# Attention loop written out straight, with its softmax two batches ahead and its projections up to three steps ahead

## The edit

The hardware loop is gone: all 67 steps (64 and the lag of three) are written out, so each is scheduled by its own number. Scores, softmax and exponentials of a batch are placed two steps ahead of its output instead of one, and the score mask three ahead instead of two. A group's four parts start at step 4g-7 (`first(g)`) instead of 4g-4; group 1 starts before step 0, and group 2 at step 2. Splitting q by heads, the statistics of x and its normalisation are spread over several steps. VectorE takes the low parts of q and k behind the residual, the logits and the statistics of its step, not ahead of them. For the first group k is made before q and in `ps_p` instead of `ps_g`, and TensorE no longer waits there for VectorE's padding of k and v (`init_dve` 2 instead of 3); a copy of the v bias moves from VectorE to ScalarE.

```diff
--- before.py
+++ after.py
@@ -215,21 +215,20 @@
         def schedule(eng, step):
-            for r in range(4):
+            for r in range(B + LAGS):
                 step(0, r)
-            with eng.Fori(0, (NGROUP - 2) // 2) as k:
-                for r in range(4, 12):
-                    step(k, r)
-            for r in range(4, 8 + LAGS):
-                step((NGROUP - 2) // 2, r)
-
-        def has_next(k, r):
-
-            return not isint(k) or 8 * k + r < B - 4
-
-        def ahead(k, r):
-
-            return not isint(k) or 8 * k + r < B - 8
+
+        def first(g):
+
+            return -1 if g == 1 else 2 if g == 2 else 4 * g - 7
+
+        def at(r, lag):
+
+            return [4 * g for g in range(1, NGROUP) if first(g) + lag == r]
+
+        def before_scores(r, lag):
+
+            return [r + lag] if r % 4 == (-lag) % 4 and 4 <= r + lag < B else []
...
@@ -305,8 +307,12 @@
                     sp.dma_start(out[bass.ds(row, S), :], x1[:, b]).then_inc(x1_out[b], 16)
                     sp.wait_ge(xn2_done, cnt(k, r - 2))
                     sp.dma_start(xn_rows[bass.ds(row, S), 0:D], xn2[:, b]).then_inc(xn2_out[b], 16)
-                if r % 4 == 3 and has_next(k, r):
-                    shift_v(k, r + 4)
+                for base in at(r, 4):
+                    shift_v(k, base)
+                for base in before_scores(r, 3):
+                    load_x(k, base)
+                for base in at(r, 2):
+                    load_c(k, base)
                 if valid(k, r, 1):
                     b = (r - 1) % 2
                     sp.wait_ge(wp_done, cnt(k, r - 1))
...
@@ -376,18 +382,21 @@
                 pool.tensor_tensor(wp_s[:, b, 1], wp_raw[:, b], wp_s[:, b, 0], ALU.subtract).then_inc(wp_done, 1)
             rstd_in(0, 0)
+            split_c(0, 0)
             low_part(0, 0, 0)
             rstd_in(0, 4)
-            split_c(0, 0)
-            low_part(0, 0, 3)
             pool.wait_ge(init_act, 2)
             pool.tensor_scalar(gx_s[:, :], gtanh[:, 0:1], 1.0 / WA, None, ALU.mult)
+            low_part(0, 0, 3)
             pool.wait_ge(bias_sum, 1)
             pool.tensor_scalar(gbo[:, :], gbo[:, :], gtanh[:, 0:1], None, ALU.mult).then_inc(init_pool, 1)
             pool.wait_ge(init_pool, 3)
             add_xb(0, 0)
+            low_part(0, 4, 0)
             def step(k, r):
+                for base in at(r, -1):
+                    rstd_in(k, base)
                 if valid(k, r, 2):
                     pool.wait_ge(st2_done, cnt(k, r - 2, 2))
                     pool.tensor_tensor(var_e2[:, :], mv2[:, 1:2], eps_t[:, 0:1], ALU.add).then_inc(var2_done, 1)
...
@@ -399,20 +408,19 @@
                     pool.tensor_tensor(mr2[:, :], mv2[:, 0:1], rstd2[:, :], ALU.mult).then_inc(mr2_done, 1)
                     pool.wait_ge(mr2_done, cnt(k, r - 2))
                     pool.tensor_tensor(shift2[:, :], zrow[:, 0:1], mr2[:, :], ALU.subtract).then_inc(shift2_done, 1)
-                if has_next(k, r):
-                    if r % 4 == 0:
-                        split_c(k, r + 4)
-                    if r % 4 == 2:
-
-                        if not isint(k) or r >= 4:
-                            pool.wait_ge(x1_done, cnt(k, r - 3))
-                        add_xb(k, r + 4)
-                if r % 4 in (0, 3) and has_next(k, r):
-                    low_part(k, r + 4, r % 4)
-                if r % 4 == 1 and ahead(k, r):
-                    rstd_in(k, r + 7)
+                for base in at(r, 3):
+                    low_part(k, base, 3)
+                for base in at(r, 0):
+                    low_part(k, base, 0)
+                for base in at(r, 1):
+                    split_c(k, base)
                 if valid(k, r, 0):
                     low_piece(k, r)
+                for base in before_scores(r, 4):
+
+                    if r >= 1:
+                        pool.wait_ge(x1_done, cnt(k, r - 1))
+                    add_xb(k, base)
             schedule(pool, step)
...
@@ -451,21 +459,23 @@
                     i.then_inc(q_hi, 1)
                 if part == 2:
                     act.wait_ge(k_ps, gcnt(k, r))
-                    act.activation(kT[:, g, 0, :, :, KPAD:KS], ps_g[:, :, :].rearrange("p c (b s) -> p c b s", b=GB), ACT.Copy).then_inc(k_hi, 1)
+                    src = ps_g if r >= 4 else ps_p
+                    act.activation(kT[:, g, 0, :, :, KPAD:KS], src[:, :, :].rearrange("p c (b s) -> p c b s", b=GB), ACT.Copy).then_inc(k_hi, 1)
                 if part == 3:
                     act.wait_ge(v_ps, gcnt(k, r))
...
@@ -490,19 +500,25 @@
                 act.wait_ge(wp_step, cnt(k, r))
                 act.activation(wp_s[:, b, 0], wp_raw[:, b], ACT.Copy).then_inc(wp_hi, 1)
-            norm_out(0, 0)
+            norm_out(0, 0, range(GB))
             act.wait_ge(weights_in, 16 * 3)
             act.activation(w_hl[:, :, 0], w_raw[:, :], ACT.Copy, scale=WA).then_inc(init_act, 1)
+            ctx_hi(0, 0)
             prep(0, 0, 0)
-            ctx_hi(0, 0)
             act.wait_ge(bias_in, 16 * 7)
+            act.activation(bv_rep[:, :, :], bv_p[:, :].unsqueeze(2).to_broadcast([P, 2, P]), ACT.Copy)
             act.activation(gtanh[:, :], gates[:, :], ACT.Tanh).then_inc(init_act, 1)
+            prep(0, 0, 2)
             prep(0, 0, 1)
-            prep(0, 0, 2)
             prep(0, 0, 3)
-            norm_out(0, 4)
+            norm_out(0, 4, range(GB))
+            weights(0, 0)
+            prep(0, 4, 0)
+            weights(0, 1)
             def step(k, r):
+                for base in at(r, 0):
+                    norm_out(k, base, (2, 3))
                 if valid(k, r, 0):
                     for h in range(2):
                         act.wait_ge(pT_ps, cnt(k, r, 2) - 1 + h)
...
@@ -518,18 +534,18 @@
                     act.activation(x2T[:, :, :], ps_m[:, D:2 * D].rearrange("p (c n) -> p c n", c=DC), ACT.Copy).then_inc(x2T_done, 1)
                 if valid(k, r, 2):
                     norm2(k, r - 2)
-                if r % 4 == 0 and has_next(k, r):
-                    ctx_hi(k, r + 4)
-                if valid(k, r, -1):
-                    weights(k, r + 1)
-                if has_next(k, r):
-                    prep(k, r + 4, r % 4)
-                    if r % 4 == 3 and ahead(k, r):
-                        norm_out(k, r + 5)
+                for base in at(r, 1):
+                    ctx_hi(k, base)
+                if valid(k, r, -2):
+                    weights(k, r + 2)
+                for part in (3, 2, 1, 0):
+                    for base in at(r, part):
+                        prep(k, base, part)
+                for base in at(r, -1):
+                    norm_out(k, base, (0, 1))
                 if valid(k, r, 0):
                     high_piece(k, r)
-            weights(0, 0)
             schedule(act, step)
...
@@ -539,9 +555,9 @@
                 g = (r // 4) % 2
                 if part == 0:
                     pe.wait_ge(xn_done, gcnt(k, r))
-                    if not isint(k) or r >= 4:
+                    if r >= 4:
                         pe.wait_ge(v_hi, gcnt(k, r - 4))
-                        pe.wait_ge(v_lo, gcnt(k, r - 4))
...
@@ -554,19 +570,25 @@
                     else:
                         pe.wait_ge(c_hi, gcnt(k, r))
                         pe.wait_ge(c_lo, gcnt(k, r))
-                        pe.wait_ge(q_hi, gcnt(k, r))
-                        pe.wait_ge(q_lo, gcnt(k, r))
+                        if r >= 4:
+                            pe.wait_ge(q_hi, gcnt(k, r))
+                            pe.wait_ge(q_lo, gcnt(k, r))
+                    dst = ps_p if part == 2 and r < 4 else ps_g
                     for co in range(DC):
                         n = 0
                         for ci in range(DC):
                             for a, b in ((0, 0), (0, 1), (1, 0)):
-                                i = pe.matmul(ps_g[:, co], w_hl[:, part - 1, a, ci, co * P:(co + 1) * P], src[:, b, ci],
+                                i = pe.matmul(dst[:, co], w_hl[:, part - 1, a, ci, co * P:(co + 1) * P], src[:, b, ci],
                                               start=(n == 0), stop=(n == 3 * DC - 1))
                                 n += 1
                     i.then_inc(q_ps if part == 1 else k_ps, 1)
                 if part == 3:
-                    pe.wait_ge(k_hi, gcnt(k, r))
-                    pe.wait_ge(k_lo, gcnt(k, r))
+                    if r >= 4:
+                        pe.wait_ge(k_hi, gcnt(k, r))
+                        pe.wait_ge(k_lo, gcnt(k, r))
+                    else:
+                        pe.wait_ge(q_hi, gcnt(k, r))
+                        pe.wait_ge(q_lo, gcnt(k, r))
                     for b in range(GB):
                         dst = ps_g[:, b // 2, (b % 2) * D:(b % 2 + 1) * D]
                         n = 0
@@ -580,10 +602,11 @@
             pe.wait_ge(const_in, 16)
             prep(0, 0, 0)
             pe.wait_ge(init_act, 1)
```

(122 more changed lines are left out.)

## The computation

```python
x = x + tanh(g_xattn) * attention(layernorm(x), ctx)   # 16 heads of 16, causal window of 16 keys
#   Q = layernorm(x) @ Wq.T + bq ; K = ctx @ Wk.T + bk ; V = ctx @ Wv.T + bv
#   15 zero rows are put ahead of K and V (no bias in them)
#   softmax(Q . K[s-15 .. s] / 4) . V[s-15 .. s], then @ Wo.T + bo
x = x + tanh(g_ffn) * experts(layernorm(x))            # 8 experts, top 2, capacity 2560
#   logits = xf @ w_g.T ; h = square(relu(buf @ c_fc)) ; h @ c_proj
```

## The kernel as it stood

| what | value |
|---|---|
| time, median of 3 runs | 1566.07 us (1564.29 to 1566.93) |
| profiled execution, its own time | 1562.86 us |
| its span in the profile | 1561.0 us |
| granted TensorE clock, mean over the span | 0.949 of full speed |
| TensorE matmul (PE) busy | 1368.4 us, 88% |
| VectorE (DVE) busy | 1084.6 us, 69% |
| ScalarE (ACT) busy | 923.6 us, 59% |
| GpSimd (POOL) busy | 710.0 us, 45% |

### Profiler output for the unedited kernel

How to read it: one execution, slowest core, us unless ns; L and a number is a source line. 1 busy time by engine, 2 the same in 40 slices (tenths; PEclk the granted TensorE clock), 3 DMA queues, 4 the chain that set the end, 5 groups by cost and what they waited for, 6 DMA issues and landing times.

```text
span 1561.0 us, 47882 instructions
## 1 busy us (share of the span) xinstructions
PE 1368.4 (88%) x15838; PEld 1123.6 (72%) x15840; DVE 1084.6 (69%) x2331; ACT 923.6 (59%) x1690; POOL 710.0 (45%) x751
## 2 busy tenths in 40 slices
PE   3888888888888888739799999999999999999996
PEld 1566666666666666612588888898888888988886
DVE  4788888888888888879556565655555555555554
ACT  2566666767666666629455555555555555555553
POOL 2445444444444545300345454544445444545454
PEclk9899899999999999955799999999999999999998
DMA  3344343444343434484123232323232323232322
GB/s 133 102 118 123 95 131 105 124 118 129 106 125 111 122 120 119 134 271 194 33 49 52 46 52 46 52 46 51 46 51 47 50 47 50 49 48 49 48 49 41
DMA packets 102787, 135.87 MB, mean 87 GB/s; under 512 B 19264, under 2 KB 80864, under 8 KB 101664
## 3 DMA queue, kind: packets, MB, share of 16 engines
q1 hardware_dynamic: 75232, 95.40, 20.3%
q0 software_dynamic: 27456, 38.96, 15.0%
HBM read 74.80 MB, written 53.23 MB: 82 GB/s over the span
## 4 chain that ended last, share of the span: by engine, by line
PE 50%; issue 1%; DMA 0%; POOL 0%; ACT 0%; DVE 0%; POOLq 0%
PE pe_h L1312 24%; PE pe_y L1326 24%; PE pe_x L1294 2%; DMA rows_in<-xn_rows,idx_st 0%; POOL out_rows L1230 0%; DVE xe_T L1376 0%; ACT xe_T L1252 0%; ACT y_sb L1263 0%; POOL rows_in L1220 0%; DVE idx_st L1366 0%; POOLq L1229 0%
## 5 line engine op out<-in xcount | busy, mean ns | idle before, releaser
L1312 PE MATMUL pe_h<-xe_T,we_sb 128*128 128x256 f16 x3408 | 421.2, 274 | 11.6 <-issue 10.0
L1326 PE MATMUL pe_y<-we_sb,h_hl 128*128 x3408 | 418.3, 273 | 0.0
L1382 DVE TENSOR_TENSOR sq_sb<-r_sb 128x512 f32<-128x512 f32 x284 | 196.1, 690 | 317.0 <-ACT r_sb L1273 315.8
L1312 PEld LDWEIGHTS pe_h<-xe_T,we_sb 128*128 x3408 | 332.9, 98 | 56.3 <-issue 16.8
L1326 PEld LDWEIGHTS pe_y<-we_sb,h_hl 128*128 128x128 f16 x3408 | 332.7, 98 | 38.6
L1220 POOL DMA_INDIRECT rows_in<-xn_rows,idx_st x146 | 147.1, 1008 | 437.5 <-PE pe_x L1294 311.8
L1230 POOL DMA_INDIRECT out_rows<-y_sb,idx_st x142 | 248.4, 1749 | 46.4 <-issue 42.8
L1273 ACT ACTIVATE r_sb<-pe_h 128x512 f32<-128x512 f32 x284 | 167.6, 590 | 162.0 <-PE pe_h L1312 162.0
L1385 DVE TENSOR_TENSOR h_hl<-sq_sb,h_hl 128x512 f16<-128x512 f32 x284 | 196.5, 692 | 21.1
L1277 ACT ACTIVATE h_hl<-r_sb 128x512 f16<-128x512 f32 x284 | 178.9, 630 | 19.7
L1263 ACT ACTIVATE y_sb<-pe_y,p_st 128x256 f32<-128x256 f32 x142 | 67.3, 474 | 176.0 <-PE pe_y L1326 166.8
(11 more groups left out here) (160 smaller groups left out, 2016.0 us busy)
## 6 DMA issues: line engine op xcount, KB each, us to landing
wp_raw<-in_w SPq DMA_DIRECT2D x64, 256.0 KB, 4.2
w_split<-wp_s SPq DMA_DIRECT2D x64, 256.0 KB, 3.0
we_sb<-w_split SPq DMA_DIRECT2D x8, 2048.0 KB, 15.3
xg<-in_x SPq DMA_DIRECT2D x18, 512.0 KB, 6.0
cg<-in_ctxT SPq DMA_DIRECT2D x18, 512.0 KB, 6.7
out_rows<-x SPq DMA_DIRECT2D x64, 128.0 KB, 2.4
xn_rows<-xn SPq DMA_DIRECT2D x64, 128.0 KB, 1.8
vw<-vw SPq DMA_DIRECT2D x32, 192.0 KB, 2.5
```

Source lines behind the costliest of these rows:

```text
L1312: i = pe.matmul(ps_h[:, c % 2, half * MT:(half + 1) * MT], weights(v, w, ci * F + f * P, P), xT[:, b, a, ci], start=(ci == 0 and w == 0 an ...
L1326: i = pe.matmul(ps_y[:, b, s, 0:D], h_hl[:, c % HR, a, half * MT + s * P:half * MT + (s + 1) * P], weights(v, w, at, D), start=(c == 0 and ...
L1382: dve.tensor_tensor(sq_sb[:, c % 2], r_sb[:, c % 2], r_sb[:, c % 2], ALU.mult).then_inc(sq_done, 1)
```

## Measured

Run time went down by 2.4%.

| | before | after |
|---|---|---|
| median | 1565.65 us (4 runs, 1564.29 to 1566.93) | 1526.47 us (4 runs, 1525.6 to 1530.34) |
| profiled execution, its own time | 1562.86 us | 1530.34 us |
| its span | 1561.0 us | 1528.5 us |
| first softmax sum of batch 0 starts | 46.01 us | 40.67 us |
| first VectorE operation of routing starts | 672.48 us | 641.24 us |

The ratio of the times is 0.9755 (95% interval 0.9736 to 0.9773): 38.4 us faster, 35.5 to 41.3. The two profiled executions lie only 32.5 us apart, as the one of after is the slowest of its four; 31.2 of these 32.5 us are gone when routing starts, so the gain lies in attention.

The account below looks back on a forecast made before the run. VectorE was taken to bound attention, busy 88.84 of 100 us. Turns, evenness and start, 16 + 15 + 9 = 40 us, gave 1526 us, with 1508 to 1547 us holding it 8 times in 10.

Parts of the forecast that it names:

- Turns of the loop: Attention loop: TensorE's seven issue waits, one per round, hold up VectorE; written out, all 16 us counted as won.
- The way to the other side: Attention written out: TensorE stalls 2.4 us every two steps, 32 stalls cost 76 us, near 1601 us; slower's chance 0.05.
- Start: Before attention: first projection no longer waits for padding, 7 us, and k in other banks, some 2 more; together 9 us.
- Evenness: Attention: low_q and low_k not ahead of logits, group work over four steps; a third of 49 us waits, 15 us.
- Looking one batch further ahead brings little by itself: Attention: the extra batch ahead gains little alone, because scores and outputs still share single banks; no size given.
- VectorE's work stays the same: Attention: VectorE's work unchanged apart from one copy at the start, so only its idle time can be won.

## Review

### Why the prediction was right in its time and mixed in its terms

The change made the kernel 38.4 us faster (1526.47 us; 1526 was forecast). The main cause is that VectorE, which bounds attention, loses less time there: its last softmax sum starts 31.8 us earlier in the profile, of which 21.0 us are less idle time and 10.8 us less busy time. The idle time went at the loop's turns (12.4 us by writing the loop out), in the crowded last steps, and in part at the start. No single piece carries it. The prediction summed 16 us for the turns, 9 us for the start and 15 us for evenness, 40 us, all of it idle time. That the sum came within 2 us of the result is partly luck: two terms missed in opposite ways, and a third of the gain seen in the profile is work that VectorE does in less time, which the forecast had excluded.

- **Turns of the loop, 16 us forecast, 12.4 us measured** with the loop of the kernel before written out (1553.24 us, ratio 0.9921), including up to some 2 us for statistics beyond the end that this also drops. The mechanism held: TensorE's seven issue waits (16.6 us) vanished and VectorE's wait for the scores fell from 9.2 to 1.1 us. The size was 4 us too large, as TensorE's wait was counted as if VectorE stood still all that time: up to its last sum VectorE had only 8.2 us less idle time. By the Trainium skill, page "Runtime: NRT & Kernel Launch", section "Instruction fetch mechanics", a taken branch to a target outside the current window stalls the fetch, while straight code is prefetched. The trace agrees: 2.4 us a turn in the loop, and no such wait when written out. The forecast didn't name the clock's part in a turn: behind four of them TensorE's transposes took 1.26 to 1.68 us instead of 1.06.
- **The way to the other side**, written-out code that stalls TensorE once in every two steps (1601 us), did not happen: the gain of the loop written out alone excludes it.
- **Start, 9 us forecast.** The first scores do come 8.1 us earlier than before the change. But putting the old start back into the changed kernel showed that this is not what it is worth: the first scores came 8.8 us later, and 4.2 us of this were won back within eight steps. The median rose to 1541.54 us, 15 us above the changed kernel (15.7 by the ratios); 3.2 us of that are one group at TensorE's lower clock in the profiled run, and the rest is not explained. So between 4.6 and 15.7 us, and the agreement with 9 us proves little.
- **Evenness, 15 us forecast**, as a third of 49 us of VectorE's waits. The 49 us were 65.6 us of VectorE's waits less 16.6 us of TensorE's, so two engines' waits were mixed; the third was a guess. The term is about the size of what is left over (38.4 less 12.4 for the turns and 5 to 16 for the start leaves 10 to 21), but the forecast's reason, that the low parts of q and k no longer stand ahead of the logits, is not what carries it. Those waits (32.6 us) did go when low parts and half of the head split were moved to the end of the step in the kernel with its loop written out, yet it gained just 2.5 us, not resolved: TensorE stood 9.5 us more ahead of the next transposes and 14.8 us ahead of the scores, for the head split. Putting the order back in the changed kernel cost 5.8 us, and in its profile two groups in which TensorE's clock stayed low were 6.5 us longer. More came from the other half of the reason, the spreading of the group work: with the projections one step earlier than before the change, instead of three, the kernel took 1534.27 us, 7.7 us more. In its profile 7.3 us were lost in the 48 middle steps and 6.2 us in the last seven intervals, with 7.7 us won back at the beginning. With the full lead the group's work is done before the last steps: the last seven intervals took 50.2 us against 61.2 before, paid for in the first eight (85.05 against 77.32).
- **"Looking one batch further ahead brings little by itself"** held. With softmax one batch ahead again the kernel took 1531.63 us; its steady groups are step for step as long as with two, and the intervals overlap. That the single banks are the reason was not tested.
- **"VectorE's work stays the same" missed.** VectorE's busy time fell by 11.7 us in the whole run, by 10.8 us up to its last softmax sum. Of that, 7.2 us are the head splits of q (52.2 to 45.0 us for 64 instructions of the same shape), and 1.9 us are statistics of a group beyond the end, which the loop had made for nothing. The total forecast is owed partly to this.

The single costs of taking a piece away (12.4, 15.7, 7.7, 5.8 and 3.8 us) add up to 45 us, more than the 38.4 us of the whole. They can't be read as shares: the 3.8 us are not resolved, the low clock is in several of them, and the pieces may overlap.

The timeline (start, us, engine, operation) shows two head splits on VectorE in the kernel before, what GpSimd did then, and two of them in the kernel after.

```profile
306.49 1.88 DVE L758 TENSOR_SCALAR qd<-q_hl,cst 128x2048 f16<-128x2048 f16 x2
```
```profile
304.81 2.35 POOL L346 TENSOR_TENSOR xb<-xg,gbo 128x1024 f32<-128x1024 f32 x1
```
```profile
317.40 1.41 DVE L788 TENSOR_SCALAR qd<-q_hl,cst 128x2048 f16<-128x2048 f16 x2
```

Before, the split started while GpSimd's add ran to 307.16 us, and the pair took 1.88 us; after, GpSimd's add stands elsewhere and the pair takes 1.41 us. Over the whole run one such split takes up to 1243 ns before and at most 836 ns after, with medians of 745 and 744 ns. Before, 15 of the 64 splits took over 800 ns, and these 15 are the ones that overlap GpSimd's add. The Trainium skill, page "SBUF — State Buffer", section "Who interferes with whom", says that VectorE and GpSimd share one pair of ports as an exclusive lock. The trace agrees: the pair overlaps the last 0.67 us of GpSimd's add and takes 0.47 us longer.

### What to carry to other kernels

Price a loop's turn by what it leaves the bounding engine idle (here 12.4 us for seven turns that showed 16.6 us on TensorE), and test it alone by writing the loop out; look also for work that the loop does beyond the end. A wait that is taken away on an engine ahead of the bound one is not a gain: 32.6 us of waits for the logits went, and 24.3 us of other waits came on the same engine. Look at the first and the last steps apart from the steady ones: leading work by some steps moves time from the end to the start, and where it meets idle time there it is won. When a piece taken back costs what was forecast, look at the lengths of the steps too: here a late start was half won back, and single steps at a low clock made up for it. And compare the busy time of the bounding engine before and after, not only its waits: the same instructions took 7.2 us less once another engine's work stood elsewhere.

### What the runs showed of the hardware

The changed kernel makes its TensorE clock worse in attention: up to the last softmax sum the granted clock is 0.95, against 0.96 before and 0.98 with only the loop written out. Once in nearly every group TensorE stands 2.29 us waiting for VectorE's outputs (12 times, besides one of 2.50 us at the start and one of 2.39 us near the end), and the transposes that follow the 12 run slowly. TensorE in the kernel after:

```profile
327.47 0.48 PE L621 MATMUL ps_s<-bandb,identb 128*128 128x384 bf16 x2
330.25 1.94 PE L649 MATMUL ps_p<-cst,es 128*128 128x128 f32 x8 [2.29 <-DVE osb L887]
331.98 1.06 PE L657 MATMUL ps_o<-cst,osb 128*64 128x128 f32 x4
```

Two stretches around it, columns: PE, PEld, VectorE, ScalarE and GpSimd busy, clock, DMA share, GB/s.

```profile
327.00:330.00 3.00, 0.95 (x8) 0.54 (x6) 2.96 (x7) 2.70 (x4) 0.19 (x1) 0.96 0.28 84
330.00:333.30 3.30, 3.05 (x14) 2.70 (x14) 3.18 (x8) 2.90 (x6) 2.77 (x2) 0.52 0.89 264
```

The granted clock is 0.52 there, about the lower level of 1.2 GHz, and the transposes take 1.94 instead of 1.06 us, those of the outputs 1.06 instead of 0.60 us. That step is the longest of the group (11.02 us).

The wait does not always bring the fall. With the low parts put back ahead of the residual, the same wait of 2.3 us came 12 times; in three of them the clock stayed up and the transposes took 1.06 us. The group then took 36.55 us, and 37.93 us on average in the seven groups in which the clock fell once. So a fall costs about 1.4 us a group there. If it costs as much in the changed kernel, its 12 falls cost some 17 us; this is an estimate, and a kernel without the 2.29 us waits was not tried.

In the kernel whose projections lead by one step TensorE had one slow set of transposes of 1.94 us in attention, and the mean clock was 0.953 against 0.945; this hides part of what the lead is worth. In the kernels with softmax one batch ahead, with the old start and with the low parts first, single steps reached 13.9 to 14.0 us. In the old-start kernel that step's matmuls of q took 4.94 instead of 2.76 us: the slow level lasted on. Such steps may be why runs of one kernel spread by 3 to 9 us here. The mean clock of each run points that way: with the low parts moved to the end of the step beside the loop written out, the run of 1546.07 us had 0.954, and the other three, 1550.29 to 1552.07 us, had 0.945 to 0.947.
